# Two decoder layers on one core: one activation table, an order of jobs for each engine, and fewer copies of keys, queries and maxima

**Profile.** The page is one execution under the profiler, slowest core; times in us unless marked ns, Lnnn a source line. Parts: engine busy times, 40 slices in busy tenths (PEclk is TensorE's granted clock), DMA queues, the critical chain, the costliest instruction groups (busy, mean ns, idle before and its releaser), DMA issues. The chain is left out here.

```text
span 666.3 us, 7392 instructions
## 1 busy us (share of the span) xinstructions
PE 409.7 (61%) x2396; PEld 210.2 (32%) x2396; DVE 310.6 (47%) x723; ACT 320.6 (48%) x564; POOL 135.5 (20%) x136
## 2 busy tenths in 40 slices
PE   4566658576856555587546524656567665786753
PEld 2232323242423322243223222333233333332442
DVE  4655534444443242545446655555335343545634
ACT  4533533565456641343473373245655654567403
POOL 2491002222222100000000110333223321232410
PEclk9678777787877765676678555788778878878975
DMA  8302001103200000000000101012111341121000
GB/s 218 102 2 48 1 15 45 37 16 78 51 1 1 0 0 2 2 1 1 0 0 7 44 24 24 13 36 59 33 25 42 71 112 32 37 48 36 10 0 8
DMA packets 34581, 21.36 MB, mean 32 GB/s; under 512 B 9520, under 2 KB 33392, under 8 KB 34544
## 3 DMA queue, kind: packets, MB, share of 16 engines
q1 hardware_dynamic: 34544, 20.90, 13.0%
HBM read 6.36 MB, written 0.26 MB: 10 GB/s over the span
## 5 line engine op out<-in xcount | busy, mean ns | idle before, releaser
L881 ACT ACTIVATE Pr<-SC 128x512 f32<-128x512 f32 x160 | 94.0, 589 | 96.3 <-PE SC L614 62.5
L1176 DVE TENSOR_REDUCE maxima<-AUX 128x1 f32<-128x512 f32 x96 | 63.3, 685 | 26.9 <-PE AUX L716 26.7
L716 PE MATMUL AUX<-K,Q 128*128 128x512 f16 x96 | 42.1, 481 | 48.1 <-DVE maxima L1176 16.4
L637 PE MATMUL ACC<-Pr,V 128*64 128x256 f32 x384 | 68.5, 448 | 0.0
L555 POOL TENSOR_TENSOR Psum<-Pr 128x512 f32<-128x512 f32 x24 | 30.4, 1265 | 175.8 <-ACT Pr L881 175.8
L613 PE MATMUL SC<-Q,K 128*128 128x256 f16 x192 | 58.3, 322 | 7.5 <-DMA Q<-mrow 7.3
L614 PE MATMUL SC<-Q,K 128*128 128x256 f16 x192 | 58.2, 321 | 0.0
L1178 DVE TENSOR_REDUCE maxima<-AUX 128x2 f32<-128x512 f32 x64 | 41.9, 684 | 29.0 <-PE AUX L726 28.9
L557 POOL TENSOR_TENSOR Psum<-Psum,Pr 128x512 f32<-128x512 f32 x24 | 30.4, 1269 | 97.6 <-ACT Pr L881 97.6
L607 PE MATMUL SC<-Qr,Kr 97*128 97x512 f16 (+1 forms) x64 | 32.1, 502 | 24.8 <-DMA Qr<-mrow 24.6
L1083 DVE TENSOR_TENSOR Zs<-ACC,Zs 128x256 f32<-128x256 f32 x24 | 10.2, 425 | 75.7 <-ACT Zs L956 75.7
(11 more groups left out here) (345 smaller groups left out, 875.2 us busy)
## 6 DMA issues: line engine op xcount, KB each, us to landing
K<-Kh SPq DMA_DIRECT2D x96, 64.0 KB, 2.1
K<-Kl SPq DMA_DIRECT2D x48, 64.0 KB, 2.1
Q<-Qh SPq DMA_DIRECT2D x48, 64.0 KB, 2.1
Q<-Ql SPq DMA_DIRECT2D x48, 32.0 KB, 1.9
Qr<-mrow SPq DMA_DIRECT2D x64, 0.5 KB, 1.7
Q<-mrow SPq DMA_DIRECT2D x48, 0.5 KB, 1.7
csth<-in_const_dram SPq DMA_DIRECT2D x1, 532.0 KB, 6.1
zn<-in_c_Wq_dram SPq DMA_DIRECT2D x1, 512.0 KB, 8.6
```

The lines of the kernel that those rows point to most:

```text
L637: last = mm(ACC[64 * h:64 * h + 64, a % 2, 0:S], V[:, b * 4 + 2 * k + half, (2 * u + h) * 64:(2 * u + h + 1) * 64], Pr[:, c % 3, (2 * half ...
L716: last = mm(dst, Q12[:, r, e, rows], K1[:, r, e, :], start=True, stop=True)
L881: A(Pr[:, c % 3, half * 512:(half + 1) * 512], SC3[:, m % 3, :], ACT.Exp, scale=SCALE[p]).then_inc(sem("exp_done"), 1)
L1176: last = v.tensor_reduce(maxima[:, i % 2, t, m:m + 1], src, AX, ALU.max)
```

**Timings so far.**

- time, median of 3: 668.04 us (664.23 to 670.8)
- profiled execution: time, span: 668.06 us, 666.3 us
- mean granted clock of TensorE: 0.753
- PE, DVE, ACT, POOL busy: 61%, 47%, 48%, 20%
- activation table loads on ACT, all groups: 86 of 1,283 ns
- chain that ended last: PE 14%, DVE 12%, ACT 8%, issue 4%, SPq 2%, DMA 2% of the span; its shares sum to 42%, so it is followed back to about 386 us
- table loads among the chain's 55 longest pieces: 18 of 1.28 us

**Computes.**

```python
x = x + A(LN(x)); x = x + X(LN(x), ctx); x = x + F(LN(x))     # layer 0
x = x + D(LN(x)); x = x + Y(LN(x), ctx); x = x + E(LN(x))     # layer 1
# A: x + softmax(q k^T / sqrt 8) v Wout, 16 heads of 8
# X: softmax(q k^T / 8) v Wout + bout, 8 heads of 64, 512 keys
# F: attention of 16 heads of 8 whose keys are split in two classes
sim = (qg_n * q_n).sum(-1).mean(-1); pos = (sim - sim.min()) / (sim.max() - sim.min()) > 0.9
x_pos, x_neg = masked_attn(pos), masked_attn(~pos)            # 5 register tokens: the mean of both
# D: delta rule, 16 heads of 8, a scan over the tokens, q and k normalised
state = state * (1 - beta * k k^T) + beta * v k^T;   out_t = state @ q_t
out = (LN(out) * ln_g + ln_b) * silu(x @ Wg) @ Wout
# Y: as X, 16 heads of 64
# E: LN(gelu(x @ absmean(W_fc)^T)) @ absmean(W_proj)^T, absmean: weights of -1, 0, 1
```

**Change tried.** The table set that holds both Exp and Ln is preloaded once at ScalarE's start. The single list becomes five lists, one for each engine, and AUX banks are given out in TensorE's order. The rows of maxima of a unit go out in one DMA. ScalarE writes the high halves of keys and queries to two places with one broadcast write, straight into `K1` and `Q12`; `Kh` and `Qh` are gone, four key DMAs and three query DMAs a unit stay of six and four, and the second matmul of the scores reads 65 partitions.

```diff
+ORDERS = {name: [named(word) for word in text.split()] for name, text in (
+    ("sp", """
+        turn/0/0 turn/1/0 turn/2/0 turn/3/0 turn/4/0 turn/5/0 k/8/0 k/9/0 turn/6/0 q/8/0 turn/7/0 q/9/0 q/10/0 k/10/0 turn/8/0 turn/9/0
...
+    ("pe", """
+        xT/0/0 cT/0/0 kq/0/0 kq/1/0 kq/2/0 max/0/0 max/0/1 v/X0/0 v/X0/1 cT/1/0 max/0/2 xT/0/1 max/0/3 v/X0/2 max/1/0 max/1/1 max/1/2
...
+BANK = {job: n for n, job in enumerate(job for job in ORDERS["pe"] if job[0] in BANKED)}
...
-                for j in range(2 if a_wide(a) else 4):
-                    dst = Q12[64 - 64 * j:65 - 64 * j, w_at[a] % 3, 2 + j, :] if a_wide(a) else \
-                        Qr[MAXROW:MAXROW + 1, b, u % 3, j, :]
-                    sp.dma_start(dst, mrow[j:j + 1, a % 2, :]).then_inc(sem(f"rows{a % 2}"), 16)
+                if a_wide(a):
+                    sp.dma_start(Q12[64:65, w_at[a] % 3, 2:4, :], mrow[0:2, a % 2, :]).then_inc(sem(f"rows{a % 2}"), 16)
+                else:
+                    sp.dma_start(Qr[MAXROW:MAXROW + 1, b, u % 3, :, :], mrow[0:4, a % 2, :])\
+                        .then_inc(sem(f"rows{a % 2}"), 16)
...
-                for h in range(2):
-                    own, other = slice(64 * h, 64 * h + 64), slice(64 - 64 * h, P - 64 * h)
-                    for dst, src in ((K1[own, r, h, :], Kh[own, e, :]), (K1[other, r, h, :], Kh[own, e, :]),
-                                     (K2[own, r, h, :], Kl[own, e, :])):
-                        sp.dma_start(dst, src).then_inc(sem(f"placed_k{e}"), 16)
+                for dst, src in ((K1[64:128, r, 0, :], K1[0:64, r, 0, :]), (K1[0:64, r, 1, :], K1[64:128, r, 1, :]),
+                                 (K2[0:64, r, 0, :], Kl[0:64, e, :]), (K2[0:64, r, 1, :], Kl[64:128, e, :])):
+                    sp.dma_start(dst, src).then_inc(sem(f"placed_k{e}"), 16)
...
+                sp.dma_start(Q12[0:64, r, 1:4:2, :], Q12[64:128, r, 2, :].unsqueeze(1).to_broadcast([64, 2, S]))\
+                    .then_inc(sem(f"placed_q{e}"), 16)
                 for h in range(2):
-                    own, other = slice(64 * h, 64 * h + 64), slice(64 - 64 * h, P - 64 * h)
-                    sp.dma_start(Q12[own, r, h:h + 3:2, :], Qh[own, e, :].unsqueeze(1).to_broadcast([64, 2, S]))\
-                        .then_inc(sem(f"placed_q{e}"), 16)
-                    sp.dma_start(Q12[other, r, h, :], Ql[own, e, :]).then_inc(sem(f"placed_q{e}"), 16)
+                    sp.dma_start(Q12[64:128, r, h, :], Ql[64 * h:64 * h + 64, e, :]).then_inc(sem(f"placed_q{e}"), 16)
...
-            alone(nc.gpsimd.memset(Q12[:].bitcast(F32), 0.0), "q_zero")
...
+            alone(nc.gpsimd.memset(K2[64:65, :, :, :], 1.0), "k2_set")
...
-                        last = mm(dst[:, h * S:(h + 1) * S], K2[:, r, h, keys], Q12[:, r, 2 + h, :], start=False, stop=True)
+                        last = mm(dst[:, h * S:(h + 1) * S], K2[0:65, r, h, keys], Q12[0:65, r, 2 + h, :], start=False, stop=True)
...
-            for job in ORDER:
+            nc.scalar.preload_act_table_set(LN_EXP)
+            for job in ORDERS["act"]:
...
-                    dst = Kh[:, w % 2, :] if kind == "k" else Qh[:, w % 2, :]
-                    A(dst, src if kind == "k" else src[:, 0:S], ACT.Identity).then_inc(sem("high_done"), 1)
+                    dst = K1[:, w % 3, :, :] if kind == "k" else Q12[:, w % 3, 0:3:2, :]
+                    cols = SC if kind == "k" else S
+                    A(dst, src[:, 0:cols].unsqueeze(1).to_broadcast([P, 2, cols]), ACT.Identity).then_inc(sem("high_done"), 1)
```

More of the change, by code:

```diff
@@ L64 @@
           "dp", "dt", "dj", "do", "dy", "dw", "tg", "tt", "eh", "et", "eo")
[L67 to L101, removed]
@@ L104, in a_wide @@
 def a_wide(a):
     return UNITS[a][0] in "XY"
[L108 to L205, removed]
@@ L217, with nth @@
+BANK = {job: n for n, job in enumerate(job for job in ORDERS["pe"] if job[0] in BANKED)}
+def nth(engine, *kinds):
+    return {job: n + 1 for n, job in enumerate(job for job in ORDERS[engine] if job[0] in kinds)}
 INPUTS = {
@@ L279, in decoder @@
         Q12 = sb("Q12", [P, 3, 4, S], F16)
-        Kh = sb("Kh", [P, 2, SC], F16)
         Kl = sb("Kl", [P, 2, SC], F16)
-        Qh = sb("Qh", [P, 2, S], F16)
         Ql = sb("Ql", [P, 2, S], F16)
@@ L354, in decoder @@
         ACC = ctx.enter_context(nc.psum_tensor("ACC", [P, 2, 512], F32))
-        n_exp = nth("sc")
-        n_mask = nth("kq")
-        n_high = {job: i + 1 for i, job in enumerate(j for j in ORDER if j[0] in ("kq", "k", "q"))}
-        n_norm = nth("ln1", "dv1", "ev1")
-        n_xn = nth("ln2")
+        n_exp = nth("act", "sc")
+        n_mask = nth("dve", "kq")
+        n_high = nth("act", "kq", "k", "q")
+        n_var = nth("dve", "ln1", "dv1", "ev1")
+        n_norm = nth("act", "ln1", "dv1", "ev1")
+        n_xn = nth("dve", "ln2")
         w_at = {a: i for i, a in enumerate(WIDE)}
@@ L378, in placed @@
             i = w_at[a]
-            engine.wait_ge(sem(f"placed_{kind}{i % 2}"), (i // 2 + 1) * 16 * (6 if kind == "k" else 4))
+            engine.wait_ge(sem(f"placed_{kind}{i % 2}"), (i // 2 + 1) * 16 * (4 if kind == "k" else 3))
         def rows_sent(engine, a):
             same = [y for y in range(a + 1) if y % 2 == a % 2]
-            engine.wait_ge(sem(f"rows{a % 2}"), 16 * sum(2 if a_wide(y) else 4 for y in same))
+            engine.wait_ge(sem(f"rows{a % 2}"), 16 * len(same))
         def chunk(a, k):
@@ L477, in _ @@
                 load(Qx[:, b].rearrange("p u j r -> p (u j r)"), ch[:, R_QX:R_QX + 16 * REG], "qx_in")
-            for job in ORDER:
+            for job in ORDERS["sp"]:
                 kind, i, j = job
                 if (kind, i) == ("k", WIDE[0]):
-                    sp.wait_ge(sem("q_zero"), 1)
-                    sp.wait_ge(sem("k2_set"), 6)
+                    sp.wait_ge(sem("k2_set"), 1)
                 if kind == "turn":
@@ L520, in _ @@
             alone(nc.gpsimd.memset(ones[:], 1.0), "ones_set")
-            alone(nc.gpsimd.memset(Q12[:].bitcast(F32), 0.0), "q_zero")
-            for h in range(2):
-                for r in range(3):
-                    alone(nc.gpsimd.memset(K2[64 - 64 * h:P - 64 * h, r, h, :].bitcast(F32), 0.0), "k2_zero")
-                for r in range(3):
-                    alone(nc.gpsimd.memset(K2[64 - 64 * h:65 - 64 * h, r, h, :], 1.0), "k2_set")
+            alone(nc.gpsimd.memset(K2[64:65, :, :, :], 1.0), "k2_set")
             def halves(high, low, src, name):
@@ L558, in sums @@
                     alone(nc.gpsimd.tensor_tensor(t, t, e[:, 1, :], ALU.add), "sums_done")
-            for job in ORDER:
+            for job in ORDERS["pool"]:
                 kind, i, j = job
@@ L767, in banked @@
                     a = AT["F", i, j]
+                    if j == 0:
+                        pe.wait_ge(sem("class_rows"), 16 * 8)
                     pe.wait_ge(sem("qx_done"), n_mask["kq", a, 0] - len(SMALL) // 2)
@@ L850, in banked @@
                 last.then_inc(sem("aux_ready"), 1)
-            for job in ORDER:
+            for job in ORDERS["pe"]:
                 kind, i, j = job
@@ L887, in inverse_root @@
                 return A(dst, between, ACT.Exp, scale=-0.5)
-            n_roots = nth("ln1", "gq1", "cr", "dn", "dv1", "ev1")
+            n_roots = nth("act", "ln1", "gq1", "cr", "dn", "dv1", "ev1")
             n_dens = {a: i + 1 for i, a in enumerate(WIDE)}
-            for job in ORDER:
+            nc.scalar.preload_act_table_set(LN_EXP)
+            for job in ORDERS["act"]:
                 kind, i, j = job
@@ L957, in _ @@
                 elif kind == "ln1":
-                    act.wait_ge(sem("var_done"), n_norm[job])
+                    act.wait_ge(sem("var_done"), n_var[job])
                     t = slice(2 * j, 2 * j + 2)
@@ L1110, in _ @@
             over = lambda r: r.unsqueeze(2).to_broadcast([P, r.shape[1], 8])
-            for job in ORDER:
+            for job in ORDERS["dve"]:
                 kind, i, j = job
@@ L1136, in _ @@
                     own = x[:, 2 * j:2 * j + 2, :]
+                    dve.wait_ge(sem("xn_done"), n_xn["ln2", i, j])
                     if i == 0:
-                        dve.wait_ge(sem("xn_done"), n_xn["ln2", 0, j])
                         then(v.tensor_tensor(own, own, xn[:, 2 * j:2 * j + 2, :], ALU.add))
@@ L1168, in _ @@
                     if kind == "k":
-                        free(v.tensor_tensor(Kl[:, e, :], src, Kh[:, e, :], ALU.subtract), job)
+                        free(v.tensor_tensor(Kl[:, e, :], src, K1[:, w_at[i] % 3, 0, :], ALU.subtract), job)
                     else:
-                        free(v.tensor_tensor(Ql[:, e, :], src[:, 0:S], Qh[:, e, :], ALU.subtract), job)
+                        free(v.tensor_tensor(Ql[:, e, :], src[:, 0:S], Q12[:, w_at[i] % 3, 0, :], ALU.subtract), job)
                 elif kind == "max":
```

132 lines of the change are left out of this document (128 added, 4 removed).

**Predicted.** No engine was taken as full: time went into waits between engines inside one common order, with TensorE's granted clock averaging 0.75. Sum: 668 - 40 - 48 - 25 + 5 = 560 us, between 515 and 608.

**After the run.** Faster: a run takes 34.8% less time than it did.

The kernel after takes 436.24 us (median of 4, 433.32 to 438.23) against 669.42 us for the kernel before on the same chip. The ratio is 0.6519, 95% interval 0.6458 to 0.658: 233 us are gone. Executions more than 1.5% above the fastest of their kernel count as slow and are left out of all ratios, so a ratio can differ a little from that of the medians beside it.

What follows compares the result with a forecast made beforehand.

Steps and rivals of the forecast that it cites:

- the loads: ScalarE's table loads: a preload at the start removes about 75 of 86, some 96 us of ScalarE; counted as 40 us gained.
- the orders: TensorE's waits for normalised x and rows of maxima: own orders fill these holes; two thirds of 72.6 us, 48 us.
- The discount: Table loads on the chain of waits: about 55 us over the span, cut to 40 us as the next wait meets some.
- a lump of 25 us: Smaller waits of the same kind, plus a higher granted clock of TensorE in denser stretches: 25 us gained together.
- 5 us of cost: ScalarE writing keys and queries twice: an estimated 15 us of extra writes, mostly hidden, counted as 5 us lost.
- The opposite side: Fixed orders not fitting real durations: engines stand at their queue heads, TensorE's holes outgrow the loads' gain, 680 us; slower 0.03.

**Why the direction was right and the size was not.**

The forecast was 560 us, between 515 and 608, a gain of 108 us; the change gave 233. The direction was right, and so were the two main items, the loads and the orders; every item was too small. The main cause of the measured outcome is this: TensorE, the busiest engine, stood 256.6 us of the span before, and the change took away 165 us of that, with another 65 us off the time of the same matmuls. The five orders did most of it (119 us alone), then the table loads (66 us alone), then the DMA side (13 us alone, 50 us once the others were in). Every combination of the three parts was timed (times by ratio to before):

| | old DMA side | new DMA side |
|---|---|---|
| old order, loads as before | 668.0 | 655.2 |
| old order, one table | 601.7 | 572.3 |
| new orders, loads as before | 549.0 | 519.6 |
| new orders, one table | 485.4 | 435.5 |

Alone the parts give 66, 119 and 13 us, 198 in all; together 232.5. Even the sum of the parts alone would have left the range. The forecast fell short of the 232.5 us by 124.5: 46 in the orders, 26 in the loads, 18 in the DMA side, and 34 that no part gives alone.

**Table loads: taken as 40 us, worth 66 alone and 84 beside the other parts.** The step read 18 loads of 1.28 us among the longest pieces of a chain that covers 280 us, scaled them to 55 us, and took off a quarter for the next wait behind. The count was right (77 loads, 99 us of ScalarE, gone with the preload alone). The discount was wrong: two thirds of the freed ScalarE time came off the kernel, and beside the other parts 84 of 99 us did. What grew there is not what TensorE waits: alone the preload took 61 us off its standing and 5 off its busy time, beside the other parts 51 and 28. A load shows under other engines' names: with the preload alone, the wait of TensorE for the normalised x, which VectorE ends, fell from 48.0 to 32.3 us, and that of VectorE for the reciprocals from 75.7 to 32.6. The Trainium skill, in "ScalarE: Activation LUTs", section "What ACT_TABLE_LOAD costs", gives 1,283 ns for a load and about 1,380 ns more of drain; the load agrees to the nanosecond with the trace, but ScalarE is idle only 0.4 us in all ahead of 20 loads, so no such drain is seen here.

**The orders: taken as 48 + 25 = 73 us, worth 119 alone and 137 at the end.** This was the term most out of size. The step looked at the two named waits of TensorE, 48.0 us for the normalised x and 24.6 us for rows of maxima, and took two thirds of their 72.6 us, though TensorE stood 256.6 us in all. The two did fall much as said: with all parts in, they are 14.4 us and gone, 58 us less. But the waits that were put into a lump of 25 us together with the clock held far more: TensorE stands 165 us less in the kernel after, 107 us of it outside the two. Its wait before the maxima products of cross attention alone fell from 48.1 to 8.0 us. With TensorE's new order as one common list on all engines, and the one table and the new DMA side in, the kernel took 483.4 us, against 570.8 with the old list; own orders for the other four engines gave the last 47. So most of it is a better list, with other units' work ahead of each wait, and a third is the freedom of each engine to lag or lead.

**The clock: not set apart in the sum.** PE's busy time fell by 65 us with the same matmuls, as the granted clock rose from 0.753 to 0.873; the 128x256 score matmul went from 322 to 274 ns:

```profile
L613 PE MATMUL SC<-Q,K 128*128 128x256 f16 x192 | 58.3, 322 | 7.5 <-DMA Q<-mrow 7.3
L603 PE MATMUL SC<-Q,K 128*128 128x256 f16 x192 | 46.4, 274 | 1.4 <-DMA Q<-mrow 1.3
```

The forecast had this inside its 25 us. With the orders alone busy time fell by 32 us, with the preload alone by 5, with the DMA side alone by under 1. A clock raised by other means did not clearly help: with idle matmuls put into holes of the old kernel, one execution ran at a granted clock of 0.819, its own matmuls 47 us shorter, and took 657.9 us, three others at 0.80 took 668 to 670, against 664.8 to 670.5 without; in the new kernel the clock rose to 0.93 in the trace and the time was 440.9 us, against 436.24. The idle matmuls can also delay what stands behind them, so how much of the 65 us is a cause of its own stays open.

**The DMA side: taken as 5 us of cost, with its gain counted among the waits; worth 13 us alone, 29 beside either other part, and 50 beside both.** The doubled writes cost what was estimated: 1,025 - 588 = 437 ns for each of 24 keys, and some 210 for the queries, 15.6 us of ScalarE. What was not read is SyncE, which issues one DMA after another at about 0.6 us: 352 issues became 208. In the old order a shorter queue only uncovered VectorE's maxima behind it (TensorE's waits on DMAs fell by 33 us, those on VectorE rose by 20). With the change in and only the rows of maxima sent in two or four DMAs as before, SyncE's issues and the landing of transfers hold 16% of the chain that ended last, in place of 8%, and the kernel took 465.1 us. With keys and queries placed as before, and the rows of cross attention in two DMAs, it took 472.0. In the run with the old rows both shares doubled, from 4 to 8%, so how much of the cost is the issuing and how much the landing is not shown.

**Adding the terms up.** The sum took each gain as if it could only shrink in company, met by the next wait. Instead 34 us came that no part gives alone. Loads and orders merely add up: together, with the old DMA side, they give 182.6 us, alone 66.3 + 119.0 = 185.3. The surplus comes only where the DMA side is in too. The busy times, one trace each, of the preload alone, the DMA side alone, the orders alone, and all three (spans 600.2, 652.9, 546.5 and 436.4 us) show where it lies:

```profile
PE 404.9 (67%) x2396; PEld 209.0 (35%) x2396; DVE 315.0 (52%) x723; ACT 223.7 (37%) x487; POOL 135.5 (23%) x136
PE 409.0 (63%) x2396; PEld 212.4 (33%) x2396; DVE 309.5 (47%) x723; ACT 334.3 (51%) x564; POOL 132.2 (20%) x124
PE 377.9 (69%) x2396; PEld 191.8 (35%) x2396; DVE 312.0 (57%) x723; ACT 319.2 (58%) x565; POOL 139.1 (25%) x136
PE 344.8 (79%) x2396; PEld 180.5 (41%) x2396; DVE 316.4 (73%) x723; ACT 234.7 (54%) x488; POOL 135.3 (31%) x124
```

Alone the parts take 61, 13 and 88 us off TensorE's standing, 162 in all, and together 165: in total the standing adds up, though not pair by pair (orders and DMA side together took 114 us off it, alone 88 and 13). Its busy time falls by 5, under 1 and 32 us alone, 37 in all, and by 65 together. So nearly all of the surplus, 28 of 31 us in these traces, shows as the same matmuls taking less time, at a granted clock of 0.873 against 0.766, 0.748 and 0.824 alone. That the clock is the cause of the surplus, and does not merely go with it, no run shows. That the orders were laid out for the new DMA side is a rival for a part of it: beside the DMA side the orders are worth 136 us, in place of 119, and no run has orders laid out for the old one. The opposite side, that fixed orders would not fit the real durations, did not come about: no run of the new orders was near the 668 us of before.

**What to carry to other kernels.**

When several engines share one list and none is full, size a change from the whole standing time of the busiest engine (here 256.6 us), not from the one or two waits that have names, and ask how much of it the change leaves standing. Parts of a change need not be worth the same together as alone: here one that gave 13 us by itself gave 50 once its neighbours were in, so try a weak part again then. Keep the busiest engine's standing and busy time apart in the account: here the standing added up, and the surplus was in the busy time. Count issues of the engine that starts the DMAs as work like any other.

**What the runs showed that was not expected.**

Where Ln and Exp alternate, the kernel before loaded a table for each of the two in 38 of its 44 roots and reciprocals, 76 of all 86 loads, though one set held both. Once that set was loaded ahead, hardly any of them needed a load: with the preload alone 9 loads were left in all. The Trainium skill, "ScalarE: Activation LUTs", section "Table sets: the hidden batching unit", counts one load for an Ln followed by an Exp, as that set has both; the trace of before shows two for 20 of 24 reciprocals, so the measurement decides. And idle matmuls that raised the granted clock from 0.75 to 0.80 or more, and made the kernel's own matmuls 47 us shorter in the trace, gave the kernel before one execution at 657.9 us and three at 668 to 670, too little to tell from the 664.8 to 670.5 us without them.
